# Token numbers copied out of the row ring, a group's load cut into parts, and places moved within the gating loop

**Profile.** One profiled execution on the slowest core, in us unless ns is written; L12 is line 12 of the kernel. 1 busy time (PEld: TensorE's weight loads), 2 busy tenths in 40 slices (PEclk: granted clock), 3 DMA queues, 4 the chain that ended last, 5 costly groups with the idle time before them and its releaser, 6 DMA issues.

```text
span 1513.6 us, 24672 instructions
## 1 busy us (share of the span) xinstructions
PE 1246.1 (82%) x7952; PEld 661.6 (44%) x7952; DVE 1006.5 (67%) x2744; ACT 713.8 (47%) x1111; POOL 276.5 (18%) x352
## 2 busy tenths in 40 slices
PE   6556388855899999989989989999999998678265
PEld 5546234423444444434434434444434433458265
DVE  6635244545878977878878877877878770147354
ACT  2211265620156656656656656656656678122011
POOL 5734345540000000000000000000000000337444
PEclk9998688875579998999989989998989999985577
DMA  9354256786160080080070160160160000740453
GB/s 314 80 136 135 78 167 222 222 202 145 22 97 9 1 123 6 2 122 6 13 111 6 19 105 6 19 105 6 24 101 6 5 8 5 197 140 12 116 138 92
DMA packets 114300, 125.66 MB, mean 83 GB/s; under 512 B 50714, under 2 KB 85471, under 8 KB 109896
## 3 DMA queue, kind: packets, MB, share of 16 engines
q1 hardware_dynamic: 105320, 122.39, 35.6%
q0 software_dynamic: 8864, 1.81, 0.7%
HBM read 83.68 MB, written 69.25 MB: 101 GB/s over the span
## 4 chain that ended last, share of the span: by engine, by line
PE 43%; DMA 21%; issue 12%; DVE 12%; POOL 4%; ACT 3%; SPq 3%; POOLq 1%; DVEq 0%; ACTq 0%
PE psum L1122 14%; PE psum L1079 13%; DMA att_d<-ob 10%; PE psum L1101 6%; DVE pmax L1390 5%; DMA xs<-xr_d 3%; DVE unread_max L1392 2%; DMA att<-att_d 2%; POOL xr_d L744 2%; DMA ks<-k_d 2%; DMA x_d<-yt,xs 1%; DMA out_dram<-yt,xs 1%; PE psum L1108 1%; PE psum L964 1%; PE psum L1046 1%
## 5 line engine op out<-in xcount | busy, mean ns | idle before, releaser
L919 ACT ACTIVATE prob<-psum 128x1024 f32<-128x1024 f32 (+3 forms) x640 | 541.2, 896 | 312.1 <-PE psum L1101 191.6
L1390 DVE TENSOR_REDUCE pmax<-psum 128x1 f32<-128x512 f32 x768 | 488.5, 684 | 60.2 <-PE psum L1079 57.3
L1079 PE MATMUL psum<-ks,qs 48*128 48x512 f32 (+3 forms) x1280 | 471.6, 488 | 62.9 <-DMA ks<-k_d 25.0
L1079 PEld LDWEIGHTS psum<-ks,qs 48*128 48x128 f32 x1280 | 209.4, 200 | 385.2 <-DVE pmax L1390 191.4
L1101 PE MATMUL psum<-qs,ks 50*128 50x512 f32 (+3 forms) x1280 | 325.8, 414 | 10.5 <-ACT prob L919 9.8
L1122 PE MATMUL psum<-prob,vg 128*32 128x512 f32 (+3 forms) x2560 | 320.3, 575 | 0.0
L1392 DVE CUSTOM_DVE_ANT_0 unread_max<-psum,mask_q 128x128 bf16<-128x128 f32 (+3 forms) x512 | 231.0, 485 | 59.3 <-PE psum L1079 57.6
L1101 PEld LDWEIGHTS psum<-qs,ks 50*128 50x128 f32 x1280 | 171.4, 197 | 39.1 <-ACT prob L919 34.4
L806 POOL TENSOR_TENSOR mhl<-nmax,mhl 128x16 f32<-128x16 f32 x32 | 7.0, 220 | 902.9 <-DVE mhl L1402 902.9
L1007 PE MATMUL psum<-ident,xs 128*128 128x128 f32 x156 | 40.9, 354 | 90.2 <-DMA xs<-xr_d 88.7
L870 ACT CAST xnT<-psum 128x256 fp32r<-128x256 f32 x78 | 29.1, 373 | 172.4 <-PE psum L1007 172.4
(11 more groups left out here) (132 smaller groups left out, 1090.7 us busy)
## 6 DMA issues: line engine op xcount, KB each, us to landing
xs<-xr_d SPq DMA_DIRECT2D x78, 256.5 KB, 2.9
qs<-q_d SPq DMA_DIRECT2D x48, 256.0 KB, 9.1
ks<-k_d SPq DMA_DIRECT2D x48, 256.0 KB, 19.8
xt<-x_d SPq DMA_DIRECT2D x64, 128.0 KB, 3.4
v_d<-vt SPq DMA_DIRECT2D x32, 256.0 KB, 3.1
q_d<-part SPq DMA_DIRECT2D x32, 256.0 KB, 2.7
k_d<-part SPq DMA_DIRECT2D x32, 256.0 KB, 3.0
vg<-v_d SPq DMA_DIRECT2D x8, 1024.0 KB, 25.5
```

What stands on the lines that cost most here:

```text
L919: act.activation(prob[:, n % NPB, 2 * p:2 * p + 2, c0:BLK], psum[:, 2 * p:2 * p + 2, c0:BLK], ACT.Exp, scale=SCALE).then_inc(c_exp, 1)
L1079: pe.matmul(psum[:, shared_bank(slot), 0:width], qs[z][p0:p0 + ROWS, h // 2, q0:q0 + P], ks[z][p0:p0 + ROWS, h // 2, c * BLK:c * BLK + wid ...
L1390: dve.reduce_max(top, psum[:, shared_bank(slot), 0:width], AX_X).then_inc(c_mxread, 1)
```

**Old kernel.**

| what | value |
|---|---|
| time, median of 3 | 1502.88 us (1500.98 to 1514.01) |
| the profiled execution's own time | 1515.32 us |
| its span in the trace | 1513.6 us |
| mean granted clock of TensorE, share of full speed | 0.867 |
| PE busy | 1246.1 us (82%) |
| DVE busy | 1006.5 us (67%) |
| ACT busy | 713.8 us (47%) |
| POOL busy | 276.5 us (18%) |
| chain that ended last: att_d<-ob (DMA) | 10% |
| the same: xs<-xr_d (DMA) | 3% |
| the same: xr_d L744 (POOL) | 2% |

**Task.**

```python
x = x + 0.5 * ffn(layernorm(x))      # x: (2, 2048, 256)
x = x + attn(layernorm(x))           # 16 heads of 16, causal
x = x + 0.5 * ffn(layernorm(x))

def ffn(x):                          # 8 experts of 256 x 256
    gates = softmax(einsum('btc,ec->bte', x, Wr) + br)
    mask = (gates > 0.5)             # at most one expert for a token
    h = einsum('btc,edc->bted', x, We) + be
    return einsum('bted,bte->btd', h, mask)

def attn(x):                         # q, k: low-rank part and rotary part, then gelu
    scores = einsum('bhqd,bhkd->bhqk', q, k) / sqrt(16)     # causal mask
    return einsum('bhqk,bhkd->bhqd', softmax(scores), v) @ wo + bo
```

**Modification.** The token numbers of a slot are copied by POOL from `xs` to a tensor `tok` of their own, and the indirect store takes its row numbers there. A load into the ring waits for the three readers of the slot six before (the turn on PE, the bias on DVE, the copy on POOL) and no longer for its store. In DVE's loop the places of block n-2 come right behind the normalisation of block n, ahead of the gates. In the full attention steps the 13 loads of the next group are issued one at quad 1 and two at each of quads 2 to 7, each pair behind a wait for the product of an earlier quad.

```diff
@@ col_of, tail_of, xb
+            tok = sbe("tok", [P, NSLOT], U32)
@@ load_rows (SyncE)
                     if k >= IN_RING:
                         o = k - IN_RING
-                        sp.wait_ge(*f.at("y_out", 16 * (o // OUT_RING + 1), o % OUT_RING))
+                        sp.wait_ge(*f.at("row_turned", o + 1))
+                        sp.wait_ge(*f.at("xb", o + 1))
+                        sp.wait_ge(*f.at("tok", o + 1))
                     sp.dma_start(xs[:, k % IN_RING, :], xr_d[bass.ds(row, P), :]).then_inc(f["row_in"][k % IN_RING], 16)
@@ load_group (SyncE)
+            def load_part(u, g, k):
+                n = len(Q_STACK)
+                if k == 4 * n:
+                    sp.dma_start(vg[u][:, :, :], v_d[bass.ds(g, 1), :, :, :].rearrange("o p j f -> p (o j) f")
+                                 ).then_inc(c_v[u], 16)
+                    return
+                dst, src, stack = ((qs[u], q_d, Q_STACK), (ks[u], k_d, K_STACK))[k // (2 * n)]
+                row, e = k // 2 % n, k % 2
+                p0 = HALF * e + row * HD
+                sp.dma_start(dst[p0:p0 + HD, :, :].bitcast(F32),
+                             src[stack[row], bass.ds(g * FEAT, FEAT), :].rearrange("(a e d) s -> e d a s", e=2, d=HD)[e]
+                             ).then_inc(c_stack[u], 16)
+
             def load_group(u, g):
-                (the 12 loads of qs and ks in loops, then vg)
+                for k in range(LOADS + 1):
+                    load_part(u, g, k)
@@ sync_step
                     elif e[0] == "pv" and e[1] == -1 and kind == "both":
                         sp.wait_ge(c_pv, NQ * (s - 1) + NPB)
-                        load_group(u, s)
+                        load_part(u, s, 0)
+                    elif e[0] == "scores" and kind == "both" and e[2] == 0 and 2 <= e[1] < 2 + LOADS // 2:
+                        n = e[1]
+                        sp.wait_ge(c_pv, NQ * (s - 1) + NPB + n - 2)
+                        load_part(u, s, 2 * n - 3)
+                        load_part(u, s, 2 * n - 2)
@@ ffn_pool (POOL)
+                def keep_token(k):
+                    pool.wait_ge(*f.at("row_in", 16 * (k // IN_RING + 1), k % IN_RING))
+                    pool.tensor_copy(tok[:, k:k + 1], xs[:, k % IN_RING, IDENT:XW].bitcast(U32)).then_inc(f["tok"], 1)
+
+                keep_token(0)
                 for k in range(NSLOT):
                     r = k % OUT_RING
+                    if k + 1 < NSLOT:
+                        keep_token(k + 1)
+                    pool.wait_ge(*f.at("tok", k + 1))
                     pool.wait_ge(*f.at("y", k + 1))
                     pool.indirect_dma_start(
-                        out=dst, out_offset=bass.IndirectOffsetOnAxis(ap=xs[:, k % IN_RING, IDENT:XW].bitcast(U32), axis=0),
+                        out=dst, out_offset=bass.IndirectOffsetOnAxis(ap=tok[:, k:k + 1], axis=0),
@@ ffn_vector (DVE)
                     if n < NBLK:
                         normalise(n)
+                    if n >= 2:
+                        places(n - 2)
                     if 1 <= n <= NBLK:
                         gates(n - 1)
                     if n + 1 < NBLK:
                         statistics(n + 1)
                     if 1 <= n <= NBLK:
                         choose(n - 1)
-                    if n >= 2:
-                        places(n - 2)
```

More of the change, by code:

```diff
@@ L410, in ffn_semaphores @@
                      "rank", "g3", "place", "scat", "count", "t1", "table", "zero", "row_turned", "high", "low",
-                     "mm", "xb", "y", "ids")
+                     "mm", "xb", "y", "ids", "tok")
             single = {k: sem(f"f_{k}") for k in names}
@@ L421, in build @@
             ("eps", "rstd", "gate", "gexp", "mask", "cum", "rank", "place"), NBLK)
-        by_slot = dict.fromkeys(("row_turned", "high", "low", "mm", "xb", "y"), NSLOT)
+        by_slot = dict.fromkeys(("row_turned", "high", "low", "mm", "xb", "y", "tok"), NSLOT)
         other = {"g1": 2 * NBLK, "g2": 3 * NBLK, "g3": 3 * NBLK, "scat": 16 * NT, "count": 1, "t1": 12, "table": 3,
@@ L584, in store_parts @@
                                      part[:, a, r, :].bitcast(F32)).then_inc(b_out, 16)
-            def load_group(u, g):
[L587 to L595, removed]
+            def load_part(u, g, k):
[10 more added lines that the diff above has]
+                             ).then_inc(c_stack[u], 16)
+            def load_group(u, g):
+                for k in range(LOADS + 1):
+                    load_part(u, g, k)
             def ones(u):
```

**Forecast.** It took DVE's waits for a store to bound attention and loads waiting for stores to bound the row stages; 17 + 12 = 29 us off 1502.9 gave 1474 us, range 1462 to 1492.

**After the run.** Faster: a run takes 3.9% less time than it did.

The changed kernel took 1446.65 us (median of 4, 1443.98 to 1452.75) beside 1508.45 us before (median of 4): a ratio of 0.9612, interval 0.9541 to 0.9682. It is 3.9% faster, twice what was forecast. The two profiled executions took 1515.32 and 1443.98 us, with spans of 1513.6 and 1441.9 us.

A forecast was written before the change was run, and what follows sets the result against it.

The forecast's parts named there:

- The row stages: Two row stages: loads no longer waiting for stores save 5 us a stage, 10 to 12 us for two.
- POOL would set it afterwards: Row stages after the change: POOL's scatter, gap, copy and wait set the pace, 1.6 us a slot, 0.15 us less.
- five rings, 52.0 us, or 1.73 us a slot: Row stage before: store and waiting load alternate once per ring of six, from 97.48 to 149.49 us.
- Attention: Six full attention steps: the store behind three load parts instead of thirteen lands before DVE needs it; 17 us off.
- the sum: Attention: six DVE waits for the store, longest 3.9 us, come to 17.0 us on the path, counted as the gain.
- The range: Whole kernel: 1462 to 1492 us, allowing for half the row stages' term or a lower granted clock on denser PE.
- The places: DVE's order in the gating: POOL repeats every 6.56 us, so earlier places give at most a microsecond; counted as nothing.
- The slower side: Row stages: POOL's copy and waits at 1.0 us a slot instead of 0.3 add 43 us, ending at 1529; slower 0.05.

**Why the prediction was right in kind and half of it in size.**

**Main cause.** The kernel became 3.9% faster (ratio 0.9612, 0.9541 to 0.9682) because two waits for stores went away, that of the row loads for the store which still read their buffer and that of DVE for the store of an attention output, and each had cost two to three times what its wait or its chain seemed to say. In the two traces the row stages gave 36.8 us and attention 32.2 us of 71.7. With the token copies and their shorter wait alone the row stages gave 37.4 us, and with the load spread alone six attention steps gave 32.4 us, each in its own trace.

**The row stages: mechanism right, the term mis-sized.** The prediction said that loads waiting for stores set the pace and that POOL would set it afterwards; the first is shown, and the second is not: POOL then runs almost without gaps, but so does DVE. The failing step was "five rings, 52.0 us, or 1.73 us a slot". It divided by a ring of six, but the engines work one slot ahead, so a loop holds five slots: those 52.0 us covered 26 slots (one loop had six), and the whole stage ran at 73.7/38 = 1.94 us. The counted scatters in POOL's timeline would have shown it. The pace afterwards was near the forecast: 1.47 us against 1.6. So a slot gave 0.46 to 0.51 us instead of 0.15, and a stage 17 to 19 us instead of 5 or 6. With the token copies alone the two stages took 56.0 and 55.1 us, like those of the whole change; with a ring of eight and the store wait kept they took 57.8 and 56.2, as 10.4 us shared by seven slots asks.

**Attention: the wait right, its consequence left out.** The prediction took off the 17.0 us that DVE waited for an output buffer. The wait did vanish. But each of these six stops also kept PE still for some 2 to 4 us, and behind it the granted clock was about 0.50 for another 5 to 13 us in which PE was busy all the time. In one step the same 235 matmuls took 36.33 us of PE's time instead of 30.34. The stretches with the stop took 227.7 us before and 188.9 after, 38.7 us for 17.0 us of waiting; part of it was a late, short dip of the clock that after the change falls outside these stretches, and the six whole steps gave 34.4 us. The Trainium skill, page "TensorE: Matmul & The Clock Gate", section "Part 1: The HAM clock gate", says that half clock is the array's default and that activity releases it; the windows agree, with 1.00 before the stop, 0.50 behind it, and 1.00 again after some time of busy PE. The step that failed is the sum: it priced a stop of PE by its length alone. The range allowed for a lower clock on a denser PE, and the clock went the other way: 0.867 to 0.901 on average.

**What cured attention.** It is the place of one store in the queue. With that store issued ahead of the burst of 13 loads, and the burst left whole, the six steps took 636.0 us, against 635.1 with the whole change, 637.1 with the load spread alone, and 662.5 to 673.8 in three kernels that keep the wait. From issue to landing the store took 2.0 us there instead of some 25, and the clock stood at 1.00 in both stretches shown. The Trainium skill, page "DMA: Bandwidth & Descriptors", section "Queues, rings and completion order", says that each DMA engine takes the descriptors of a ring in order; the trace before agrees, with a store on the chain that took 25.6 us from 871.31 us on, right behind the loads.

**The places: little, as forecast.** They were given no time, or at most a microsecond. From the last product of the output projection to the first scatter of the second row stage the changed kernel took 81.6 us, the five kernels without the move 83.0 to 83.8: about 2 us, read from traces and not timed alone.

**The slower side.** The price of 1.0 us a slot for POOL's copy did not come: the copy took 0.20 us in the median, and the gap before a scatter shrank from 0.30 to 0.16 us.

**Left open.** After the change POOL and DVE both run nearly without gaps, and the kernel with eight buffers and no copy on POOL ran at the same pace. There POOL still waited 7.1 and 4.0 us for DVE's output between first and last scatter, which points to DVE. Which of the two sets the pace after the change was not tried.

**What to carry to other kernels.**

Count the slots that a wait loop really spans, from the instructions of one engine, before dividing by the size of a ring: each look-ahead in program order takes one away. Price a stop of TensorE by the time that its matmuls need behind it, at the granted clock of those windows, and not by the stop alone. And look at what stands ahead of a small store in its queue: moving one line may be worth as much as rearranging the whole load.

**What the runs showed of the hardware.**

A stop of PE of some 2 to 4 us was followed by 5 to 13 us at half clock with PE busy (51.1 us in all behind the six stops before). Without the six stops the six steps took 635.1 to 637.1 us in three kernels, with them 662.5 to 673.8 us in three others, where the waiting itself was 13.7 to 17.3 us. Four MB of loads in one burst, at a DMA share of 0.92 to 0.97 in windows of the kernel before (0.93 with the store ahead), did not slow PE or DVE measurably: the steps with the burst took 636.0 us and those with the spread load 635.1 to 637.1. A store of 128 KB landed 2.0 us after its issue ahead of that burst and some 25 us after its issue behind it. An indirect store of 128 rows kept POOL busy for 0.97 to 1.02 us in the median when the row numbers came from a column of a 513-word row, and for 0.98 to 1.04 us when they came from a tensor of their own, over all traces: no difference that would stand out; a 128 x 1 copy cost 0.20 us.
